# Register arithmetic of the accumulation banks, in the building of a graph's adjacency on TensorE

## What was changed

The banks of the next window are held in two more registers, which are computed behind the matmuls of the window's first step; ahead of them are only moves. The matmuls of both forms of a step read the bank registers themselves instead of copies (`snap`) of them. The window counter starts at 1 and is also raised behind the matmuls.

```diff
+                next_cells = pe.alloc_register("next_cell_bank")
+                next_blocks = pe.alloc_register("next_block_bank")
...
                 def matmuls(q, i, fresh):
 
-                    at_cells = pe.snap(cell_bank, min_val=0, max_val=PAIR * (PAIRS - 1))
-                    at_blocks = pe.snap(block_bank, min_val=512, max_val=PAIR * (PAIRS - 1) + 512)
+                    at_cells = bass.RuntimeValue.of_register_unchecked(cell_bank, min_val=0, max_val=PAIR * (PAIRS - 1))
+                    at_blocks = bass.RuntimeValue.of_register_unchecked(block_bank, min_val=512, max_val=PAIR * (PAIRS - 1) + 512)
...
                     with pe.If_eq(begins, q * GRP + i):
-                        pe.reg_add(cell_bank, cell_bank, PAIR)
-                        pe.reg_alu(cell_bank, cell_bank, PAIR * PAIRS - 1, ALU.bitwise_and)
-                        pe.reg_add(block_bank, cell_bank, 512)
+                        w = pe.snap(window, min_val=1, max_val=NWIN + 1)
+                        pe.reg_mov(cell_bank, next_cells)
+                        pe.reg_mov(block_bank, next_blocks)
                         pe.reg_mov(begins, next_begin)
-                        pe.reg_add(window, window, 1)
-                        w = pe.snap(window, min_val=1, max_val=NWIN + 1)
 
                         pe.wait_ge(s_free, w)
                         matmuls(q, i, True)
                         pe.load(next_begin, st["ends_row"][0:1, bass.ds(w + 1, 1)])
                         pe.reg_sub(next_begin, next_begin, turn_at)
+                        pe.reg_add(window, window, 1)
+                        pe.reg_add(next_cells, next_cells, PAIR)
+                        pe.reg_alu(next_cells, next_cells, PAIR * PAIRS - 1, ALU.bitwise_and)
+                        pe.reg_add(next_blocks, next_cells, 512)
                     with pe.Else():
                         matmuls(q, i, False)
 
-                pe.reg_mov(cell_bank, PAIR * (PAIRS - 1))
-                pe.reg_mov(block_bank, PAIR * (PAIRS - 1) + 512)
-                pe.reg_mov(window, 0)
+                pe.reg_mov(cell_bank, 0)
+                pe.reg_mov(block_bank, 512)
+                pe.reg_mov(next_cells, 0)
+                pe.reg_mov(next_blocks, 512)
+                pe.reg_mov(window, 1)
```

## The computation

```python
def _L0_gnn_ref(users_emb, edge_row, edge_col, edge_vals):   # weights of 1 in layer 2, attention in layer 1
    for _ in range(3):
        msgs = edge_vals[:, None] * emb[edge_col]
        emb = jax.ops.segment_sum(msgs, edge_row, num_segments=3125)
        acc = acc + emb
    return acc / 4
...
x = _layernorm(x + _L0_gnn_ref(x, src, dst, edge_weight), axis=-1)
x = _layernorm(x + _L1_gnn_ref(x, ..., edge_index), axis=-1)
x = _layernorm(x + _L2_gnn_ref(x, edge_index, ...), axis=-1)
x = _layernorm(x + _L3_gnn_ref(x, src, dst, ...), axis=-1)
```

## The kernel as it stood

| | |
|---|---|
| time, median of 3 runs | 6308.8 us (6307.63 to 6309.9) |
| the profiled execution's own time | 6311.06 us |
| its span | 6309.3 us |
| PE busy in the span | 4358.8 us (69%) |
| DVE busy | 3813.8 us (60%) |
| first and last matmul of the building (L331) | 66.7 and 920.8 us |
| its matmuls of 128x400, four in each of 992 steps | 329 to 333 ns each, as records that overlap |
| mean granted TensorE clock | 0.871 |

### Its profile

How to read it: one execution, slowest core, us unless ns; L and a number is a source line. 1 busy time by engine, 2 the same in 40 slices (tenths; PEclk the granted TensorE clock), 3 DMA queues, 4 the chain that set the end, 5 groups by cost and what they waited for, 6 DMA issues and landing times. The chain is left out here.

```text
span 6309.3 us, 71860 instructions
## 1 busy us (share of the span) xinstructions
PE 4358.8 (69%) x18076; PEld 2507.0 (40%) x18077; DVE 3813.8 (60%) x4637; ACT 1978.5 (31%) x3489; POOL 3122.9 (49%) x3576
## 2 busy tenths in 40 slices
PE   5888768984007777766677776677777766776775
PEld 3444435552002222334444444444444434444443
DVE  7988752014999999423555554555555555555556
ACT  0122220002228888322333332333323223332332
POOL 5777751000000000005777776377777637777772
PEclk9999999995559999887889888888888888888887
DMA  2446568762321111346877776478787727787772
GB/s 57 130 147 183 179 195 268 276 233 83 116 91 61 51 61 51 137 155 201 249 240 245 245 247 185 123 244 250 244 248 241 221 86 244 246 249 245 243 249 60
DMA packets 716217, 1148.19 MB, mean 182 GB/s; under 512 B 74881, under 2 KB 570730, under 8 KB 696544
## 3 DMA queue, kind: packets, MB, share of 16 engines
q1 hardware_dynamic: 611536, 927.02, 43.8%
q0 software_dynamic: 104592, 220.10, 13.7%
HBM read 749.33 MB, written 397.49 MB: 182 GB/s over the span
## 5 line engine op out<-in xcount | busy, mean ns | idle before, releaser
L1406 POOL DMA_INDIRECT gathered<-P,gather_idx x2352 | 2237.3, 951 | 627.6 <-issue 575.7
L1531 DVE TENSOR_TENSOR_SCAN running<-pen_rows,running,ps 128x512 f32<-128x512 bf16 x1170 | 1434.0, 1267 | 3.1 <-issue 0.3
L1578 ACT COPY run_rows<-ps 128x512 f32<-128x512 f32 x1176 | 631.1, 588 | 2125.8 <-PE ps L1418 2122.5
L1448 PE MATMUL ps<-span_counts,powers 128*128 128x448 f32 x2100 | 1047.3, 628 | 39.1 <-DMA span_counts<-C 14.8
L1455 PE MATMUL ps<-ident,gathered 128*128 128x128 f32 x2352 | 424.6, 309 | 837.1 <-DMA gathered<-P,gather_idx 834.6
L1477 DVE COPY gather_idx<-src_cols 128x4 int32 (+1 forms) x600 | 114.7, 193 | 1337.3 <-PE ps L1455 1311.5
L1054 PE MATMUL ps<-gat_share,gat_message 128*32 128x400 f32 x1600 | 557.5, 502 | 524.1 <-ACT gat_message L997 524.1
L1455 PEld LDWEIGHTS ps<-ident,gathered 128*128 128x128 f32 x2352 | 300.8, 157 | 1214.2 <-DMA gathered<-P,gather_idx 1017.4
L1418 PE MATMUL ps<-ident,running 128*128 128x128 f32 x4704 | 739.1, 309 | 26.9 <-DVE running L1531 25.4
L313 POOL DMA_INDIRECT blocks_fetched<-unit_rows,step_block_index x496 | 642.4, 1295 | 216.3 <-issue 129.8
L1418 PEld LDWEIGHTS ps<-ident,running 128*128 128x128 f32 x4704 | 637.8, 161 | 43.8 <-issue 31.7
(11 more groups left out here) (301 smaller groups left out, 4758.6 us busy)
## 6 DMA issues: line engine op xcount, KB each, us to landing
extremes<-run_rows SPq DMA_DIRECT2D x588, 512.0 KB
pen_rows<-pens SPq DMA_DIRECT2D x294, 512.0 KB
ring<-A_blocks SPq DMA_DIRECT2D x75, 1600.0 KB, 8.0
span_counts<-C SPq DMA_DIRECT2D x525, 224.0 KB, 4.5
ring<-C SPq DMA_DIRECT2D x50, 1600.0 KB, 6.8
C<-stage_c SPq DMA_DIRECT2D x25, 1600.0 KB
A_blocks<-stage_a SPq DMA_DIRECT2D x25, 1600.0 KB
ring<-C SPq DMA_DIRECT2D x25, 1562.5 KB, 7.2
```

What stands on the lines that cost most here:

```text
L1406: pool.indirect_dma_start(out=got[:, u, q, :], out_offset=None, in_=st["P"], in_offset=bass.IndirectOffsetOnAxis(ap=idx[:, u, q:q + 1], ax ...
L1448: last = pe.matmul(ps[:, SUM + i, 0:SPAN], powers[:, u % 2, i, :], counts[:, u, :], start=start, stop=isinstance(turn, int) and turn == TU ...
L1531: last = dve.tensor_tensor_scan(run[:, u % 2, i, :], pen[:, half, i, u % 2 * EI:(u % 2 + 1) * EI], ps[:, IN + u % 2, :], start, ALU.add, op)
L1578: act.copy(rows[:, u, :, i, :], ps[:, BACK + 2 * (u % 2) + i, :].rearrange("p (q f) -> p q f", f=FEAT)).then_inc(s_rows.sem, 1)
```

## Timing with the edit

Run time stayed within half a per cent, down by 0.25%.

| | before | changed |
|---|---|---|
| time, median of 9 runs | 6308.24 us (6301.43 to 6312.21) | 6292.26 us (6285.95 to 6296.38) |
| span of the profiled execution | 6309.3 us | 6293.1 us |
| start of the first and of the last matmul of the building | 66.7 and 921.3 us | 66.9 and 910.0 us |
| length of the building between them | 854.6 us | 843.2 us |

The ratio is 0.9975, with a 95% interval of 0.9964 to 0.9985: 16.0 us less, of which the two traces show 11.4 us in the building. TensorE's mean granted clock over the building was 1.00 of full speed in both (0.998 and 0.997), so the clock is not the cause. In the changed kernel the matmul for C is on line 333 and those for A on line 335.

The account below looks back on a forecast made before the run. The prediction took TensorE's instruction stream to bound the building of the adjacency forms. From 6308.8 us it took 20 us, a third of the copies' 58 us of issue, giving about 6289 us, range 6258 to 6316.

Parts of the forecast that it names:

- TensorE's issue bounds the building: Building of the two adjacency forms: TensorE's idle time put down to its own issue, 120.2 us, hardly to VectorE, 12.9 us.
- what stands ahead of a window's first matmul is mostly hidden and what stands behind the load is open: Window beginnings: register work ahead is largely covered by work already issued; the next window's end load and what follows is not.
- The count of instructions, eight to four ahead and four more behind: Register instructions per window: eight become four ahead of a first step, four added behind; every step also loses two copies.
- between two fewer and two more for each window: Open path per window: two fewer instructions if the queue has not refilled, two more if it has; 12 us either way.
- The price, 29 ns for each, from a move on SyncE: Cost per register instruction, 29 ns, taken from the only register instruction with a duration, a move on SyncE.
- The term that carried the sum, 58 us of issue for the copies and a third of it, 20 us, to show: Two bank register copies gone from all 992 steps: 58 us of issue, about 20 us expected to show.
- a wait that the prediction had put aside: TensorE's idle time behind VectorE in the building, 12.9 us, held to be hardly a cause.
- no more than 120 us was to be had: Upper limit of the gain in the building: TensorE's idle time put down to issue, 120.2 us in 192 places.
- The other side, 6332 us if only the four instructions behind the load counted: First steps already refill the queue, so four added instructions cost 23 us; slower by over 0.2% had chance 0.17.

## Afterwards

### Why the prediction was right

**The main cause.** The gain in the building comes from the two register copies that no step makes any more, and not from moving the arithmetic behind the first matmuls. Of the 16.0 us, 11.4 lie in the building. With the copies alone taken out the building took 843.0 us, in the whole change 843.2, before 854.6; with the move alone it took 854.9. The other 4.6 us lie outside the building, and no run shows their cause.

**How near it came.** The forecast was 6289 us, within 6258 to 6316; the changed kernel took 6292.26. It named the right cause, the copies. That it came within 4 us is luck in part, as the terms below show.

**That TensorE's issue bounds the building: right, with a share of waits for VectorE's tables.** From one register or branch instruction of TensorE to the next, outside the waits and the register loads, 102 of 3,955 distances were over 50 ns longer than the shortest of their kind, together 11.9 us of 865. So the matmuls hardly ever held the stream up. One register instruction more in each of the 791 steps that begin no window, where the matmuls take longer than the issue (0.677 us against 0.61), made the kernel 44.8 us slower.

**That what stands ahead of a window's first matmul is mostly hidden and what stands behind the load is open: the observation was right, the conclusion wrong.** Lost time stood ahead of the second step and hardly ahead of the first, before as after. Take for each step by how much its first matmul began later than 677 ns after the first one of the step before: this was 149.0 us at second steps and 9.9 at first ones before, 140.5 and 5.0 after (four windows of a single step left out). But what counts is the sum of the issue. What is saved ahead of the first step only lets TensorE's stream run further ahead of its matmuls, and what is added behind the load uses that lead up, so a nanosecond was worth the same in either place. The move saved 42.9 us of issue ahead and cost 43.2 behind in the kernel that had it alone, and the building kept its length. The forecast put the move at nothing in its sum, and so it measured, but because two large terms cancel and not because both were small.

**The count of instructions, eight to four ahead and four more behind: wrong.** I counted calls of the source. The trace has fewer instructions than that: two single and two fused ones ahead, then two fused; behind the load, one single one became a fused and two single ones. The reading of the count, between two fewer and two more for each window, does not follow from it either: four fewer and four more make none, and where only those behind count, it is four more.

**The price, 29 ns for each, from a move on SyncE: wrong both ways.** It was not the only price to be had, as the trace before had TensorE's own records. A single register instruction ahead of the first matmul costs 97 ns from its start to the next one's start, 36 of them in its record. A copy within a fused instruction costs about 9.5 ns: two copies less made it 19 ns shorter.

**The term that carried the sum, 58 us of issue for the copies and a third of it, 20 us, to show: both factors were off.** The copies were 18.7 us of issue (140.1 to 121.4), and 11.6 of it showed in the building, three fifths and not a third. The two errors cancel in part: 11.6 us in place of 20. That the whole kernel still gained 16.0 owes to the 4.6 us outside the building, for which the forecast had no term. What did not show went mostly into a wait that the prediction had put aside: TensorE comes earlier to VectorE's tables, and the distances up to the compares that wait for them grew from 63.0 to 70.3 us with the copies alone gone and to 72.9 with the whole change.

**That no more than 120 us was to be had: too low.** That was the idle time put down to issue, counted from the modelled ends of matmul records. By the starts of its matmuls TensorE was 183 us late over the building, the waits for the tables among them (854.6 us against 671 for 992 steps of 0.677).

**The other side, 6332 us if only the four instructions behind the load counted: fell.** The move alone was not slower (ratio 0.9994, 0.9985 to 1.0003).

**What stays open.** The runs differ by 16.0 us, and by 15.3 when the same pair was measured again; the building by 11.4 and 12.4. The medians of the move alone (3.5 us below before, with an interval that holds zero) and of the copies alone (10.0 us) add up to 13.5 of the 15.3 us of the whole change beside them, but the traces show nothing for the first in the building. The rest of the program, from the building's last matmul to the end, took between 5369.4 and 5388.0 us in the six traces, with the same work, so a few us there can't be put down to the change or to chance. Each kernel but the changed one has a single trace.

### What to carry to other kernels

Where an engine's issue bounds a stage, go through its register and branch instructions from start to start over the whole cycle, in the steps too whose matmuls take longer than their issue, and see which distances stretch. Where none but the waits do, the engine's own work never holds its stream up, and it does not matter where in the cycle an instruction stands. Count what the trace has, not the calls: here a copy within a fused instruction cost 9.5 ns and a single instruction 97. How often it is made counts too, but only as a product: the two copies in 992 steps were 18.7 us of issue, while the two single instructions in 201 steps are 39 us, which the change moved and did not remove. What removing them would give, no run here shows. Then look at the next wait, here the tables from the other engine, for it takes a share of what is gained.

### What the runs showed of the hardware

- Register instructions on TensorE: single ones on this path took 36 ns in the record and 97 ns to the next one's start, and one behind the load 43 and 104; fused ones took 37 to 110 ns in the record. The fused one of 110 ns was followed after 168 ns. How many operations a fused one holds, no trace shows.
- The compare-and-branch was about half of a short step's issue: of 507 ns from step to step, 259 (median) passed from its start to the next instruction's in the 791 steps that jump to the other form, 209.1 us of 865.2. Where it did not jump, in the 201 steps that begin a window, the next instruction came after 127 ns (median). Its records took about 200 ns with the jump and about 70 without.
- The load of a register from SBUF took 303 ns (median) and up to 1237 ns. It was followed by its use after 362 ns (median), in all 117 us of the building, more than all the register arithmetic that was moved.
- The idle time of an engine in the profile stands where its lead, by which the instruction stream is ahead of the work, runs out, and not where the lead was spent. The 791 instructions added within windows raised the lateness at second steps from 149.0 to 194.2 us, while that within windows stayed (20.8 and 21.4).
